# Attention beside a TensorE bound: other steps for the projections of queries and keys

## The diff under test

Counted from the first step of unit U, the queries' projection moves from step -16 to -18, the first half of the keys from -14 to -16, and the second half from -11 to -12. In terms of the double steps of a unit in progress: the queries' projection goes from the first double step (steps 0 and 1) to the last (6 and 7), directly behind the turn of the maxima; the first half of the keys goes from the second, where the denominators are, to the first; the second half stays in the third, at its first step instead of its second. Unit 1 keeps its places, and unit 2 moves its second half of the keys alone.

```diff
@@ -637,7 +637,8 @@
 ITEM = [("q", 0), ("k", 0), ("k", 1)]
 ITEMS = len(ITEM)
 
-ITEM_AT = [-16, -14, -11]
+ITEM_AT = [-18, -16, -12]
+ITEM_AT_FIRST = {1: [-16, -14, -11], 2: [-16, -14, -12]}
 RAW_AFTER, TERM_AFTER, ADD_AFTER, LOW_AFTER = 1, 3, 4, 5
 
 PAIRS_MAX = KH * QT
@@ -765,12 +766,16 @@
 
             return divmod(g, KB) if 0 <= g < KB * UNITS else None
 
+        def item_step(U, j):
+
+            return KB * U + ITEM_AT_FIRST.get(U, ITEM_AT)[j]
+
         def item_at(g):
 
-            for j, at in enumerate(ITEM_AT):
-                U, s = divmod(g - at, KB)
-                if s == 0 and 1 <= U < UNITS:
-                    return U, j
+            for U in range(1, UNITS):
+                for j in range(ITEMS):
+                    if item_step(U, j) == g:
+                        return U, j
             return None
 
         def pair_at(g):
@@ -1212,7 +1217,7 @@
                     pe.wait_ge(first_sin, ITEMS)
                     wait(pe, raw_done, j)
                 else:
-                    at_step = KB * U + ITEM_AT[j]
+                    at_step = item_step(U, j)
                     pe.wait_ge(exp_done, at_step - at_step % 2 + 2)
                 out = proj_ps(U)
                 xh, xl = x_hi[:, half_cols(half)], x_lo[:, half_cols(half)]
```

## The computation

```python
H, D = 16, 64
q, k, v = split(x @ qkv_w + qkv_b)            # (B, H, S, D) each
q, k = rope(q), rope(k)                       # r0 = t0*cos - t1*sin; r1 = t1*cos + t0*sin
attn = softmax(einsum('bhqd,bhkd->bhqk', q, k) / sqrt(D))
out = einsum('bhqk,bhkd->bhqd', attn, v)
return out.reshape(B, S, H * D) @ out_w + out_b
```

## The kernel as it stood

| | |
|---|---|
| time, median of 3 runs | 501.62 us (500.15 to 502.83) |
| profiled execution | 503.24 us |
| its span on the slowest core | 501.5 us |
| TensorE busy | 459.4 us, 92% |
| VectorE busy | 351.9 us, 70% |
| ScalarE busy | 288.2 us, 57% |
| GpSimd busy | 273.2 us, 54% |
| TensorE busy from 264 to 394 us (within attention) | 125.04 of 130.00 us |

### Profiler output for the unedited kernel

One profiled execution on the slowest core, in us unless ns is written; L12 is line 12 of the kernel. 1 busy time (PEld: TensorE's weight loads), 2 busy tenths in 40 slices (PEclk: granted clock), 3 DMA queues, 4 the chain that ended last, 5 costly groups with the idle time before them and its releaser, 6 DMA issues. The chain is left out here.

```text
span 501.5 us, 7381 instructions; the slowest of 8 cores (490.9 to 501.5 us)
## 1 busy us (share of the span) xinstructions
PE 459.4 (92%) x2324; PEld 312.9 (62%) x2324; DVE 351.9 (70%) x601; ACT 288.2 (57%) x473; POOL 273.2 (54%) x199
## 2 busy tenths in 40 slices
PE   4978999999999889779999899989999987999996
PEld 3756788888887656544444455444455565778874
DVE  5779877777776688588677777778731476388663
ACT  3965666666665456435655556554543337867763
POOL 1448876666664312138585949586782101387663
PEclk9999999999999999699999999999999998999999
DMA  6208476665462101111121212111110016296510
GB/s 177 67 22 209 120 186 172 178 172 158 127 185 108 29 0 46 29 38 37 33 64 44 53 44 53 46 51 45 33 23 0 23 45 215 56 270 196 136 43 21
DMA packets 30646, 44.53 MB, mean 89 GB/s; under 512 B 9168, under 2 KB 20560, under 8 KB 30480
## 3 DMA queue, kind: packets, MB, share of 16 engines
q1 hardware_dynamic: 30608, 44.06, 33.1%
HBM read 37.83 MB, written 0.68 MB: 77 GB/s over the span
## 5 line engine op out<-in xcount | busy, mean ns | idle before, releaser
L303 POOL TENSOR_TENSOR ffn_h_lo<-ffn_h,ffn_h_hi 128x512 fp32r<-128x512 f32 x60 | 78.0, 1301 | 53.2 <-ACT ffn_h_hi L367 53.2
L1104 DVE TENSOR_REDUCE attn_mx<-attn_max 128x2 f32<-128x1024 f32 x60 | 73.2, 1221 | 43.2 <-PE attn_max L1278 42.7
L979 ACT ACTIVATE arena<-attn_st 128x1024 f32<-128x1024 f32 x64 | 63.9, 1025 | 38.2 <-PE attn_st L1329 37.9
L530 PE MATMUL ffn_bank<-ffn_x_hi,ffn_w_hi 128*128 128x512 f32 x192 | 77.2, 402 | 3.2 <-ACT arena L383 2.8
L531 PE MATMUL ffn_bank<-ffn_x_hi,w_lo 128*128 128x512 f32 x192 | 76.8, 400 | 0.0
L532 PE MATMUL ffn_bank<-ffn_x_lo,ffn_w_hi 128*128 128x512 f32 x192 | 75.6, 394 | 0.0
L897 POOL TENSOR_TENSOR arena<-arena 128x1024 f32<-128x1024 f32 x29 | 70.7, 2439 | 7.3 <-ACT arena L979 5.2
L451 DVE TENSOR_TENSOR ffn_sgc<-ffn_bank,ffn_cw_wide 128x512 f32<-128x512 f32 x72 | 49.7, 690 | 34.5 <-ACT ffn_bank L393 33.9
L367 ACT ACTIVATE ffn_h_hi<-ffn_h 128x512 fp32r<-128x512 f32 x96 | 60.1, 626 | 16.8 <-DVE ffn_h L454 15.1
L393 ACT ACTIVATE ffn_bank<-ffn_bank 128x512 f32<-128x512 f32 x72 | 41.9, 582 | 45.3 <-PE ffn_bank L532 45.0
L1341 PE MATMUL attn_o_ps<-arena,attn_vp 128*64 128x512 f32 x256 | 61.6, 602 | 1.9 <-DVE x_sb L1058 1.9
(11 more groups left out here) (216 smaller groups left out, 832.7 us busy)
## 6 DMA issues: line engine op xcount, KB each, us to landing
ffn_cw_wide<-routing SPq DMA_DIRECT2D x72, 256.0 KB, 4.2
ffn_raw<-in_w_pairs SPq DMA_DIRECT2D x64, 192.0 KB, 6.8
arena<-arena SPq DMA_DIRECT2D x84, 64.0 KB, 2.0
attn_rden<-softmax_sums SPq DMA_DIRECT2D x14, 128.0 KB, 2.9
arena<-in_rope SPq DMA_DIRECT2D x1, 1024.0 KB, 6.2
attn_w_raw<-in_w_kq SPq DMA_DIRECT2D x7, 128.0 KB, 3.3
x_sb<-in_x SPq DMA_DIRECT2D x2, 256.0 KB, 3.2
arena<-in_w_v SPq DMA_DIRECT2D x1, 512.0 KB, 6.7
```

The costliest lines, as they stand in the source:

```text
L303: nc.gpsimd.tensor_tensor(h_lo[:, i % H_RING, :], src, h_hi[:, i % H_RING, :].bitcast(F32), ALU.subtract).then_inc(lo_done, 1)
L530: nc.tensor.matmul(out, hi, mov_hi, start=first, stop=False, **kw)
L979: nc.scalar.activation(p[:, g % RING, :, :], st[g % 2][:], ACT.Exp, scale=HD ** -0.5).then_inc(exp_done, 1)
L1104: nc.vector.tensor_reduce(mx[:, qt, :, kh], max_out(U, n)[:], AX.X, ALU.max).then_inc(max_read, 1)
```

## Measured

The edit cost 1.1% of the run time.

The changed kernel takes 506.78 us (505.74 to 507.80), the kernel before beside it 500.88 us: 1.0113 times the time, 95% interval 1.0075 to 1.0150. It is 5.9 us slower, and 506.78 us lies above the predicted range.

What follows compares the result with a forecast made beforehand. The prediction took TensorE to bound the attention stage: 501.6 us, less 5.3 us for the removed keys' wait, plus 2.5 us for a new wait of the denominators, gives 498.8 us, range 496.3 to 501.8.

Steps and rivals of the forecast that it cites:

- wait for the keys' high part: In attention, TensorE's maxima matmuls wait for the rotated keys, 6.4 us in six; removing five gains 5.3 us.
- The new wait: Denominators' matmuls wait for GpSimd's last sum behind the queries' product: 0.5 us each in five units, 2.5 us back.
- strongest opposing case: Late swap makes the denominators wait 2 us in each of five units, also holding exponentials: 506.3 us; slower had chance 0.14.
- chance of 0.14: The chance given to a slower kernel, beside 0.52 for faster by over 0.5% and 0.34 for within 0.5%.

## Review

### Why the prediction was wrong

The main cause of the measured outcome: with the queries' projection moved to the last double step of a unit, its sine product, which must wait for DMAs to swap rows, came to stand ahead of the previous unit's last sum of probabilities in GpSimd's order. That sum was due for the denominators' matmuls and came about 1 us late in each of five units. This is shown: with only that pair exchanged on GpSimd the changed kernel takes 496.94 instead of 506.78 us, 0.9921 times the kernel before (0.9894 to 0.9949). A second group of waits, for VectorE, came beside it, and most of it went with the same exchange.

Point by point:

- The bound. The prediction took TensorE as the bound and its wait for the keys' high part, 6.4 us in six, as what the change removes in five units, 5.3 us. That was right: 0.9 us of it was left, in the unit that kept its place. With the two GpSimd instructions exchanged the kernel is 4.0 us faster than before, and 2.0 us of waits for VectorE are left in it; together that is near these 5.3 us.
- The new wait's place. That the denominators would wait for the last sum, behind the queries' product, was named, and it is what happened.
- The new wait's size. This is the first step that failed. It was set at 0.5 us each, 2.5 us in all; it measured 1.04, 1.03, 1.04, 1.03 and 1.51 us, 5.7 us in all. It was the difference of two long stretches: the sum due to end 9.9 us after the turn of the maxima, the denominators due 9.6 us after it. In the unit from 307.36 us the sum ended 9.56 us after the turn, and the denominators were due 8.67 us after it. The prediction, like the text on the change, had put the projection behind the turn, where the program has it in front (its step is the smaller one), and so counted one projection of 0.9 us too many between turn and denominators. Misreading the order is not the whole of it: with the program changed so that the turn does come first, the kernel took 504.76 us and the five waits were still 5.7 us. There the sum ended 10.06 us after the turn and the denominators were due at 9.16. Errors of some tenths in both stretches were as large as the 0.3 us that was read off between them.
- What was left out. The sum had no term for VectorE, and that is the second step that failed: 4.9 us of waits of the maxima's matmuls for VectorE's reductions. VectorE's first sum took 2.29 us in the unit looked at, ending 1.09 us after GpSimd's late sum had ended, where it takes 1.22 us with GpSimd's sum out of the way; the cosine product took 2.83 instead of 0.70 us, ending 0.55 us after GpSimd's next sum. TensorE's waits stand behind that product: five of 0.87 to 0.90 us, 4.4 of the 4.9 us, are for the reduction that follows it. The instructions that have one of their inputs in PSUM kept their length beside the same GpSimd work (the sum of the two rotated terms: 681 to 700 ns in all 17 of its runs). The page SBUF — State Buffer of the Trainium skill, section Who interferes with whom, states as a rule that a VectorE instruction with two inputs in SBUF contends with a GpSimd instruction that reads SBUF. By the same page's section Summary: rules for kernel authors, the one that is issued second is blocked until the first is through. The trace agrees with both: the first sum was the second to start, and of its 2.29 us about 1.1 us lie behind the end of GpSimd's sum. No run here takes the contention away by itself, so that it is what lengthens VectorE's instructions rests on these rows and the rule.
- How the two hang together. With the two GpSimd instructions exchanged, VectorE's waits fell from 4.9 to 2.0 us, its order being the same, so 2.9 us of them followed from the late sum. With VectorE's cosine product moved behind the next reduction instead, the time was 505.45 us and the late sum's 5.7 us stayed. With both moves at once it was 503.76 us, 7 us above the exchange alone, since the moved product then ran beside GpSimd's first sum and took 2.00 instead of 0.70 us.
- The sum again, with what was measured: 500.9 - 5.5 (the keys' wait, 6.4 to 0.9) + 5.7 + 4.9 = 506.0 us, against 506.78 us. From one unit's denominators to the next pass 25.21 us where it was 24.08 us; five times the difference is 5.7 us.
- The other side. The prediction's strongest opposing case, 506.3 us, named the late sum and a time within 0.5 us of the measured one, but by a wait of 2 us in each unit, where it was 1.14 us and VectorE made up the rest; that the two come to nearly the same time is luck. The exponentials that it had wait for the late sum did so, 0.6 to 1.0 us in each of the five units, but TensorE was waiting for the same sum then. Its chance of 0.14 was too small: a term whose bounds, 0.3 to 1.3 us five times, reached 6.5 us against a gain of 5.3 us did not carry a forecast of faster.

What stays open: whether the remaining 2.0 us of waits in the faster kernel can be had (1.3 us of them stand behind a held cosine product, 0.6 us behind the held product with the reciprocals), and what holds the first scores of a unit's second step, which is part of the 2 us that the turn put first gave. An experiment that leaves the sum late but frees VectorE entirely was not made.

### What to carry to other kernels

When a chain of work is moved to an earlier step, list for every engine what it now stands in front of, and look first at in-order engines where it brings a long wait (here a DMA's swap, 3.9 us from the end of the copy to the start of the product) ahead of work that another engine is due for. Moving the instruction that another engine is due for ahead of the one that waits for a DMA can turn a loss (506.78 us) into a gain (496.94 us). If a gain of 1 us a round hangs on the difference of two stretches of 10 us, count both in the program's real order, and give the difference an error of several tenths per round.

### What the runs showed of the hardware

- The durations of VectorE's instructions hold the time in which they are held beside GpSimd: its first sum took 2.29 us beside GpSimd's sum and 1.22 us with that out of the way. VectorE's busy time rose from 351.9 to 366.6 us with the same 601 instructions, so a rise in busy time can be a sign of contention and not of work. It goes both ways: GpSimd's split of the weights, 0.74 us before, took 1.70 us behind VectorE's blocked first sum.
- TensorE's clock fell behind waits of about 2 us, but not behind each of them. With the first half of the keys back in the denominators' double step, TensorE waited 1.85, 1.84, 1.82, 1.84 and 2.13 us for the last sum. The granted clock stayed at 1.00 behind the first two and fell behind the other three. In the 5.3 us behind the fourth it was 0.68, a mean between its levels of 1.2 and 2.4 GHz, and the matmuls with the values took 2.78 instead of 1.92 us. In the changed kernel, with waits of 1.03 to 1.51 us in the same place, it was 1.00 over the whole stretch from 226 to 400 us. So the length of the wait alone does not tell whether the clock falls.
